# Graph network in one launch: where the dense tiles stand in the order of steps, and where the map's entries are written

### What does this kernel compute?

```python
edge_index = jnp.stack([src, dst])
h = jnp.maximum(_layernorm(x, axis=-1), 0.0)
x = x + L0(h, edge_attr_128, src, dst, ...)
h = jnp.maximum(_layernorm(x, axis=-1), 0.0)
x = x + L1(h, edge_index, edge_attr_128, ...)

def L0(h, e_ij, src, dst, W1, b1, W2, b2, gamma, beta):
    u = segment_sum(h[src], dst, N) + segment_sum(e_ij, dst, N)
    out = relu(u @ W1 + b1) @ W2 + b2 + h
    mean = jnp.mean(out, axis=-1, keepdims=True)
    var = jnp.var(out, axis=-1, keepdims=True)
    return (out - mean) * rsqrt(var + 1e-5) * gamma + beta

def L1(nodes, edge_index, edge_features, mw1, mb1, uw1, ub1, uw2, ub2):
    src, dst = (edge_index[0], edge_index[1])
    messages = silu(concatenate([nodes[src], edge_features], axis=1) @ mw1 + mb1)
    aggregated = segment_sum(messages, dst, N)
    upd_in = concatenate([nodes, aggregated], axis=1)
    return nodes + silu(upd_in @ uw1 + ub1) @ uw2 + ub2
```

### What does the change do?

`BETWEEN` goes from 9 to 5: five dense groups stand among the source groups, and the four others move to the end of the list, so that 32 dense groups stand behind the target groups. MSG0 goes from 58 to 54 and UPD0 from 74 to 70; the list keeps 84 steps, and the number of ticks goes from 95 to 93. The map's entries were set at steps whose gather slot was free (2, 4, 7, 9, 12, 14, 17, 19 to 24, 26); now they stand at 0, 2, 3, 5, 6, 8, 9, 11, 12, 14, 15, 17, 18, 20, whether GpSimd has a gather in that step or not.

```diff
-BETWEEN = 9
+BETWEEN = 5
 BEYOND = 14
 GAP = 5
...
     FIRST_DST = kinds.index(DST)
-    free = [q for q in range(FIRST_DST - 1) if kinds[q + 3] == DENSE]
-    SLOTS = {q: [] for q in free}
+    SLOTS = {}
     for n in range(NG):
-        SLOTS[free[max(n - (NG - len(free)), 0)]].append(n)
+        SLOTS.setdefault((2 * n + 1) * (FIRST_DST - 3) // (2 * NG), []).append(n)
     free = [q for q in range(FIRST_DST - 1, MSG0) if kinds[q + 3] == DENSE and q not in SLOTS]
     GETS = dict(zip(free, range(NG)))
```

### Where does the old version spend its time?

One profiled execution on the slowest core, in us unless ns is written; L12 is line 12 of the kernel. 1 busy time (PEld: TensorE's weight loads), 2 busy tenths in 40 slices (PEclk: granted clock), 3 DMA queues, 4 the chain that ended last, 5 costly groups with the idle time before them and its releaser, 6 DMA issues. The chain is left out here.

```text
span 1205.7 us, 14255 instructions
## 1 busy us (share of the span) xinstructions
PE 802.0 (67%) x3728; PEld 515.1 (43%) x3728; DVE 937.0 (78%) x2369; ACT 896.6 (74%) x2004; POOL 750.1 (62%) x808
## 2 busy tenths in 40 slices
PE   2221343444359998878888784589889768899870
PEld 1110232323235655655565552255555435556540
DVE  3689888898996768888788879999999876686410
ACT  0376878878787887898988888899989856686420
POOL 5777666678877565667776700488887000577764
PEclk9855666666568999999999986698999889999995
DMA  5456464646422233333443334757876555776741
GB/s 151 159 138 215 143 223 153 209 157 184 138 72 67 77 108 138 123 112 113 160 152 108 108 122 169 257 187 250 282 267 227 170 179 197 255 251 228 241 163 43
DMA packets 77614, 201.84 MB, mean 167 GB/s; under 512 B 20429, under 2 KB 23366, under 8 KB 77532
## 3 DMA queue, kind: packets, MB, share of 16 engines
q1 hardware_dynamic: 57596, 174.99, 42.1%
q0 software_dynamic: 19936, 25.93, 8.1%
HBM read 110.54 MB, written 96.64 MB: 172 GB/s over the span
## 5 line engine op out<-in xcount | busy, mean ns | idle before, releaser
L959 ACT ACTIVATE work<-x_in,minus_mean_rstd,rstd 128x128 f32<-128x128 f32 x588 | 234.9, 483 | 98.9 <-DVE minus_mean_rstd L1267 98.9
L894 POOL DMA_INDIRECT x_in<-in_x,gather_index x196 | 232.3, 1185 | 56.5 <-issue 56.5
L990 ACT ACTIVATE work<-work,minus_mean_rstd,rstd 128x128 f32<-128x128 f32 x588 | 234.8, 484 | 0.0
L1044 ACT ACTIVATE h<-x,minus_mean_rstd,rstd 128x128 f32<-128x128 f32 x588 | 234.7, 485 | 0.0
L1194 PE MATMUL ps<-h1T,UW 128*128 128x512 f32 x224 | 126.5, 698 | 114.6 <-ACT h1T L979 114.6
L1350 DVE TENSOR_TENSOR y<-ps,x 128x896 f32<-128x896 f32 x56 | 60.6, 1082 | 125.2 <-PE ps L1149 113.1
L929 POOL DMA_INDIRECT msg_h<-h_dst_scratch,gather_index x98 | 130.1, 1327 | 27.9 <-issue 27.6
L300 DVE BATCH_NORM_STATS2 stats<-x_in 128x6 f32<-128x256 f32 x336 | 141.0, 423 | 7.4 <-DMA x_in<-in_x,gather_index 7.4
L878 POOL DMA_INDIRECT slot_of_node_scratch<-map_value,map_index x98 | 115.7, 1180 | 27.8 <-issue 27.8
L909 POOL DMA_INDIRECT map_value<-slot_of_node_scratch,map_index x98 | 109.7, 1119 | 31.2 <-issue 31.2
L300 DVE BATCH_NORM_STATS2 stats<-work 128x6 f32<-128x256 f32 x336 | 125.7, 414 | 0.0
(11 more groups left out here) (131 smaller groups left out, 1465.9 us busy)
## 6 DMA issues: line engine op xcount, KB each, us to landing
x_in<-in_x SPq DMA_DIRECT2D x56, 448.0 KB, 4.3
out<-y SPq DMA_DIRECT2D x56, 448.0 KB, 4.9
same_key_row<-same_key_scratch SPq DMA_DIRECT2D x22, 448.0 KB, 6.5
sumT_scratch<-sumT SPq DMA_DIRECT2D x22, 448.0 KB, 4.4
uT<-sumT_scratch SPq DMA_DIRECT2D x22, 448.0 KB, 5.2
e_in<-in_e SPq DMA_DIRECT2D x14, 448.0 KB, 5.5
eT_scratch<-hidden SPq DMA_DIRECT2D x14, 448.0 KB, 4.0
vT_scratch<-vT SPq DMA_DIRECT2D x14, 448.0 KB, 2.9
```

The source lines that it names most:

```text
L894: pool.indirect_dma_start(out=X[(s + 3) % 4][:, u, :], out_offset=None, in_=x, in_offset=bass.IndirectOffsetOnAxis(ap=IX[n % 2][:, u:u + 1 ...
L959: ins = act.activation(W[s % 4][:, u, :], X[s % 4][:, u, :], ACT.Relu, bias=nb[:, 0, u:u + 1], scale=rs[:, 0, u:u + 1])
L990: ins = act.activation(W[(s - 2) % 4][:, u, :], W[(s - 2) % 4][:, u, :], ACT.Identity, bias=nb[:, 1, u:u + 1], scale=rs[:, 1, u:u + 1])
L1044: ins = act.activation(H1[q % 2][:, u, :], Z[q % 4][:, u, :], ACT.Relu, bias=nb[:, 2, u:u + 1], scale=rs[:, 2, u:u + 1])
```

### How long did it take before?

| | |
|---|---|
| Device time, median of 3 | 1207.81 us |
| Profiled execution | 1208.35 us |
| Its span | 1205.7 us |
| TensorE busy | 802.0 us, 67% |
| VectorE busy | 937.0 us, 78% |
| ScalarE busy | 896.6 us, 74% |
| GpSimd busy | 750.1 us, 62% |
| Mean granted TensorE clock | 0.843 |

### What was expected?

The prediction took GpSimd's issues to bound the source stage and a TensorE and ScalarE chain the updates; −20 (source stage), +36 (four dense steps) and −18 (shorter end) gave −2, so about 1206 us, range 1186 to 1224.

### What happened to the run time?

Slower: a run takes 2.7% more time than it did.

The changed kernel takes 1241.89 us (median of 3 runs, 1240.45 to 1242.14) where the kernel before takes 1207.81: a ratio of 1.0274, with a 95% interval of 1.0245 to 1.0302. It is 34 us slower. The profiled execution has a span of 1239.5 us and a mean granted TensorE clock of 0.886 (0.843 before), so a lower clock is not what made it slower.

What follows compares the result with a forecast made beforehand.

Steps and rivals of the forecast that it cites:

- The limit: Source stage: GpSimd issues as many gathers and map sets as before, about 11.2 us each, in four steps fewer.
- 20 us back from the source stage: Source stage: taking out four of nine dense steps was forecast to make it 20 us shorter.
- GpSimd's limit: Source stage: 22 items of 11 us before the last source tile; target tiles near 345 instead of 361, 16 us back.
- 38 by VectorE's: Source stage: four dense steps at VectorE's 9.45 us each would give back 38 us if nothing else bound.
- update steps at the price of before: Update stage: 17 update steps keep a dense tile beside each and cost 13.2 us each as before, so no change.
- The four steps with a dense tile alone: Behind the updates: four steps of 8 to 9 us each without the update's matmuls, about +36 us.
- The way from the last y to the end: Kernel's end: 38 us become about 20, only the last dense store, seven scatters and their landing remaining; −18 us.
- The way to the slow side: Whole kernel: source stage gives back only 8 us, four dense steps cost 53, end −18; sum +27, or 1235 us.

### Why was the prediction wrong?

The prediction was 1206 us, as a sum of −20 in the source stage, +36 for four steps at the end, −18 for a shorter end, and nothing for the update steps before them. It came out at 1241.89, outside the range of 1186 to 1224.

**The main cause.** Four dense tiles were taken out of the stage of source groups, which got no shorter, and put at the end of the kernel, where they cost 34 us. With the last four dense tiles left out the changed kernel takes 1207.85 us, 34.0 us less than with them and 0.9988 of the kernel before (measured again beside it, at 1210.16 us). That the source stage gave nothing back is the work of the map's entries, which GpSimd writes in sets between its gathers: with the 14 sets left out, the first target group came 43.9 us earlier and the kernel took 1197.45 us.

**The limit was rightly named.** The prediction said that GpSimd, whose sets and gathers stayed the same in number in four steps fewer, would bind the source stage, at 11 us a block. It does: from 41.2 to 271.5 us it issues 21 blocks without a wait for a buffer, 11.0 us each, and VectorE's wait for gathered tiles goes from 7.4 to 65.0 us. Three source tiles in a row are not slow by themselves: with the map sets left out the 24 steps of the source stage took 325.3 us, against 367.1 for 28 before.

**The step that failed: 20 us back from the source stage.** The measured change is 2 us the other way (369.1 instead of 367.1 at the first target group's row of scales). The prediction had 16 us by GpSimd's limit and 38 by VectorE's, and took 20; where two limits hold, the stage gives back no more than the smaller of the two, so already 20 was more than its own reckoning allowed. For GpSimd's limit it put the last source tile at 283 us, behind 22 blocks, and added some 62 us for the dense steps behind it. GpSimd was through with the gather of that tile at 271.5, behind 21 blocks; but the tile's row of scales stands at 294.1, 22.6 us later, and from there to the first target row it is 75.0 us, in the changed kernel and in the one before alike (369.1 − 294.1, 367.1 − 292.0). So the gain could only come from an earlier last source tile, and that tile came 2.1 us later than before. The prediction never compared the date of this tile with its date in the kernel before. Before, seven map sets stood ahead of the last source gather and the other seven were done in the row of dense steps behind it; the even spread puts ten ahead. Each set is an 11 us block in front of gathers that VectorE waits for, while GpSimd sits idle for 14.9 us in the row of dense steps behind them. The spread alone, with nine dense tiles kept, made eleven sets stand ahead, the first target group 18.9 us later and the time 1226.55 us (1.0145 of before). The same 14 sets moved back in the changed kernel, so that eight stand ahead, brought the first target group 22.9 us forward, to 20.9 us ahead of the kernel before, and the time down to 1224.17 us. So the 20 us could be had, but not with the spread that the change made. The prediction treated the spread as free, and only counted blocks. GpSimd takes up its list in order, as the timeline of its blocks shows; by the Trainium skill, "PSUM — Partial Sum Buffer", section "Engine vs sequencer instructions", the queues of ScalarE, VectorE and GpSimd are strict FIFO. By that rule the trace agrees: no gather overtook a set.

**The second step that failed: update steps at the price of before.** The prediction took the 17 update steps at 13.2 us, read from the last rows of the kernel before. That is the price of a step without a dense load. From the first update step to y, the dense result, beside the last update group it was 224.6 us before and 235.6 after, +11.0. Most steps that still load a dense tile take 15 to 20 us, and there are eleven of them where there were seven. The cause of their price is SyncE's order of work. Its list of waits in the changed kernel, from 960 to 1120 us:

```profile
SPq L750 <- ACT work L958: 70.9, 9, 11.5
SPq L749 <- DVE x_beta L1303: 37.1, 8, 5.0
```

For 108 of these 160 us SyncE stands in front of the dense load, until ScalarE and VectorE are through with the buffer; only then does it issue the loads of the update's tiles, and TensorE stands waiting for them ("issue" here is a wait that the profile could not name):

```profile
1085.42 0.99 SPq L461 DMA_DIRECT2D same_key_row<-sumT_scratch  x1
...
1093.16 1.10 PE L505 MATMUL ps<-vT,UW 128*128 128x512 f32 x2 [2.65 <-issue]
```

TensorE's idle time ahead of this product is 41.7 us in all before and 66.0 us after. With only the update's loads issued ahead of the dense load, it is 21.9 us, all but the first three of the eleven steps take 13.2 to 13.3 us, and the changed kernel takes 1212.88 us, 29.0 us less; 24.2 us of it lie in the eleven steps. That is more than the 11 us lost to the kernel before, since seven of the eleven steps were as dear there: the order of the loads explains the price of a step, and the change added four such steps. So the high price is not that of a dense tile beside an update, but of a queue in which the loads that were waited for stood behind one that had to wait for its buffer. No kernel here had both repairs, the later map sets and the earlier loads, or the earlier loads without the change.

**What held.** The four steps with a dense tile alone cost 33.7 us (forecast +36, at 8 to 9 us each). That is in part luck: three of them took 7.3 to 7.6 us, and the first 11.3. The way from the last y to the end went from 38.5 to 24.0 us, −14.5 (forecast −18), and there the last scatter waits 14.7 us for the last dense store, as the prediction had it. The sum of what was measured: +2.1 in the source stage, +1.6 from there to the updates (executions that differ only in later stages lie up to 5 us apart at this place, so it says nothing), and +11.0, +33.7 and −14.5 in the last stage, which is the 33.8 us between the two profiled spans (1239.5 − 1205.7), but for rounding. Nearly all of the error lies in the source stage (22 us) and in the update steps (11 us).

**The warning in it.** The way to the slow side was given as 1235 us, by a source stage that gives back 8 us (a figure without a source) and four dense steps at the full 13.2. The outcome is 7 us beyond, for other reasons in part: the stage gave nothing, the four dense steps stayed at 33.7 us, and the 11 us came from update steps with a dense load.

### What carries over to other kernels?

When steps are taken out of a stage bound by an engine with a fixed list of work, ask which items of that list stand ahead of the one that the others wait for, and find the time of that item in both kernels; an even spread puts work ahead of it that had been hidden behind it. Price a step that moves by rows of the stage that it moves into, with the same things in it, and not by the last steps of the kernel, which no longer load anything for steps to come. In a queue that works in order, issue what is waited for now before what must first wait for a buffer.

### What did the hardware show beyond the forecast?

GpSimd's blocks do not all cost the same: an indirect issue takes 1.0 us, but some take 1.8. The timeline of the kernel before, GpSimd and VectorE together:

```profile
162.01 1.00 POOL L894 DMA_INDIRECT x_in<-in_x,gather_index  x1 [0.30 <-issue]
...
163.14 1.09 DVE L1300 TENSOR_TENSOR work<-work,c_row 128x896 f32<-128x896 f32 x1
163.32 1.82 POOL L894 DMA_INDIRECT x_in<-in_x,gather_index  x1 [0.31 <-issue]
...
165.27 1.08 DVE L1307 TENSOR_TENSOR work<-work,gamma_row 128x896 f32<-128x896 f32 x1
165.44 1.80 POOL L894 DMA_INDIRECT x_in<-in_x,gather_index  x1 [0.30 <-issue]
```

The two slow issues (1.82 and 1.80 us) fall on VectorE's operations with two operands in SBUF (163.14 to 166.35), and the same pairing stands 24.5 us on; but the issue at 167.55 took 1.00 us beside another such operation that began at 167.80. The two add 1.6 us to the block, which takes 10.8 us. The pairing holds over the source stage: of the 164 issues from 37 to 320 us 34 took over 1.4 us, each of them while such an operation of VectorE ran, and none of the 100 that met no such operation did; another 30 met one and were not slow. The Trainium skill, "Trainium Architecture — The Big Picture", section "What this means for kernel authors", has VectorE and GpSimd share one pair of ports as an exclusive lock; the slow issues agree with that, the one at 167.55 does not show it, and no run here tried it by itself, so the cause is not shown.
